# A softmax over sources whose score is made by ScalarE and GpSimd, with per-tile counts stored once

### Which function is being tuned?

```python
# L2: softmax over the edges that share idx_i, messages summed into idx_j
si, sj = x @ a_i, x @ a_j
e = leaky_relu(si[idx_i] + sj[idx_j], negative_slope=0.01)
e_exp = exp(e - segment_max(e, idx_i)[idx_i])
alpha = e_exp / segment_sum(e_exp, idx_i)[idx_i]
m = x + x @ W
out = gelu(segment_sum(alpha[:, None] * m[idx_i], idx_j))
```

### What was edited?

`turn_counts` makes the counts as uint16 first, stores them as `plain_counts`, and converts them to fp32 in a second pass. `attend_to_sources` loads `plain_counts` without differencing. Its score, before one VectorE pass `max(sj + shift, 0.01 sj)`, is now `Relu(0.99 sj + shift)` on ScalarE followed by an add of `0.01 sj` on GpSimd; the gap has two buffers, and the counts four.

```diff
+        plain_counts = dram("plain_counts", (T, P, NP), u16)
...
+            short = open_l0[:, 6 * NP:7 * NP].bitcast(u16).rearrange("p (z s) -> p z s", z=2)
...
                 @block.sync
                 def _(sp):
+                    def load(t):
+                        sp.dma_start(running[:, t % 4, :], running_counts[t]).then_inc(loaded[t % 4], 16)
+                    for t in range(3):
+                        load(t)
                     for t in range(T):
-                        if t >= 4:
-                            sp.wait_ge(counted, t - 2)
-                        sp.dma_start(running[:, t % 4, :], running_counts[t]).then_inc(loaded[t % 4], 16)
+                        sp.wait_ge(plain, t + 1)
+                        sp.dma_start(plain_counts[t], short[:, t % 2, :]).then_inc(plain_stored[t % 2], 16)
+                        if t + 3 < T:
+                            load(t + 3)
+                    sp.wait_ge(plain_stored[0], 16 * ((T + 1) // 2))
+                    sp.wait_ge(plain_stored[1], 16 * (T // 2))
 
                 @block.vector
                 def _(dve):
                     for t in range(T):
                         dve.wait_ge(loaded[t % 4], 16 * (t // 4 + 1))
                         if t >= 2:
+                            dve.wait_ge(plain_stored[t % 2], 16 * (t // 2))
+                        if t:
+                            dve.tensor_tensor(short[:, t % 2, :], running[:, t % 4, :], running[:, (t - 1) % 4, :], ALU.subtract)
+                        else:
+                            dve.tensor_copy(short[:, 0, :], running[:, 0, :])
+                        dve.drain().then_inc(plain, 1)
+                        if t >= 2:
                             dve.wait_ge(turned, G * (t - 1))
-                        if t:
-                            dve.tensor_tensor(counts[:, t % 2, :], running[:, t % 4, :], running[:, (t - 1) % 4, :],
-                                              ALU.subtract)
-                        else:
-                            dve.tensor_copy(counts[:, 0, :], running[:, 0, :])
+                        dve.tensor_copy(counts[:, t % 2, :], short[:, t % 2, :])
                         dve.drain().then_inc(counted, 1)
 
...
+            counts = open_l2[:, 2 * NP:4 * NP].bitcast(u16).rearrange("p (z s) -> p z s", z=4)
+            gap = open_l2[:, 4 * NP:6 * NP].rearrange("p (z s) -> p z s", z=2)
+            score = open_l2[:, 6 * NP:9 * NP].rearrange("p (z s) -> p z s", z=3)
...
                 @block.sync
                 def _(sp):
                     for t in range(T):
-                        if t >= 3:
-                            sp.wait_ge(counted, t - 1)
-                        sp.dma_start(running[:, t % 3, :], running_counts[t]).then_inc(loaded[t % 3], 16)
+                        if t >= 4:
+                            sp.wait_ge(divided, t - 3)
+                        sp.dma_start(counts[:, t % 4, :], plain_counts[t]).then_inc(loaded[t % 4], 16)
 
                 @block.scalar
                 def _(act):
                     def find_absent(t):
-                        act.wait_ge(counted, t + 1)
-                        act.activation(gap, counts[:, t % 2, :], ACT.Relu, bias=big_bias, scale=-BIG)
+                        act.wait_ge(loaded[t % 4], 16 * (t // 4 + 1))
+                        if t >= 2:
+                            act.wait_ge(peaked, t - 1)
+                        act.activation(gap[:, t % 2, :], counts[:, t % 4, :], ACT.Relu, bias=big_bias, scale=-BIG)
                         act.drain().then_inc(absent, 1)
-                    act.wait_ge(scored, 1)
+                    def bend(t):
+                        if t >= 3:
+                            act.wait_ge(summed, t - 2)
+                        act.activation(score[:, t % 3, :], sj_row, ACT.Relu, bias=shift[:, t:t + 1], scale=0.99)
+                        act.drain().then_inc(bent, 1)
+                    act.wait_ge(ready, 1)
+                    bend(0)
                     find_absent(0)
+                    bend(1)
+                    find_absent(1)
                     for t in range(T):
                         act.wait_ge(peaked, t + 1)
                         act.activation(score[:, t % 3, :], score[:, t % 3, :], ACT.Exp, bias=less_peak[:, t:t + 1])
                         act.drain().then_inc(raised, 1)
-                        if t + 1 < T:
-                            find_absent(t + 1)
+                        if t + 2 < T:
+                            bend(t + 2)
+                            find_absent(t + 2)
                     act.wait_ge(summed, T)
                     act.activation(summed_rows, psf[:, 0:NP], ACT.Gelu)
                     act.drain().then_inc(active, 1)
 
+                @block.gpsimd
+                def _(pool):
+                    for t in range(T):
+                        pool.wait_ge(bent, t + 1)
+                        pool.tensor_tensor(score[:, t % 3, :], score[:, t % 3, :], sj_slope_row, ALU.add)
+                        pool.drain().then_inc(scored, 1)
+
                 @block.vector
                 def _(dve):
-                    def count(t):
-                        dve.wait_ge(loaded[t % 3], 16 * (t // 3 + 1))
-                        if t:
-                            dve.tensor_tensor(counts[:, t % 2, :], running[:, t % 3, :], running[:, (t - 1) % 3, :],
-                                              ALU.subtract)
-                        else:
-                            dve.tensor_copy(counts[:, 0, :], running[:, 0, :])
-                        dve.drain().then_inc(counted, 1)
-
                     def find_peak(t):
-                        if t >= 3:
-                            dve.wait_ge(summed, t - 2)
-                        dve.scalar_tensor_tensor(score[:, t % 3, :], sj_row, shift[:, t:t + 1], sj_slope_row, ALU.add, ALU.max)
-                        dve.drain()
+                        at = slice(t, t + 1)
                         dve.wait_ge(absent, t + 1)
-                        dve.tensor_tensor_reduce(score[:, t % 3, :], score[:, t % 3, :], gap, 1.0, -BIG, ALU.subtract, ALU.max,
-                                                 peak[:, t:t + 1])
-                        dve.drain()
-                        dve.tensor_scalar(less_peak[:, t:t + 1], peak[:, t:t + 1], -1.0, None, ALU.mult)
+                        dve.wait_ge(scored, t + 1)
+                        dve.tensor_tensor_reduce(score[:, t % 3, :], score[:, t % 3, :], gap[:, t % 2, :], 1.0, -BIG,
+                                                 ALU.subtract, ALU.max, peak[:, at])
+                        dve.drain()
+                        dve.tensor_scalar(less_peak[:, at], peak[:, at], -1.0, None, ALU.mult)
                         dve.drain().then_inc(peaked, 1)
                     dve.memset(big_bias, BIG)
                     dve.tensor_scalar(shift.unsqueeze(2), si, 0.99, None, ALU.mult)
-                    dve.drain().then_inc(scored, 1)
-                    count(0)
+                    dve.drain().then_inc(ready, 1)
                     find_peak(0)
-                    count(1)
                     for t in range(T):
                         if t + 1 < T:
                             find_peak(t + 1)
                         dve.wait_ge(raised, t + 1)
-                        dve.scalar_tensor_tensor(score[:, t % 3, :], score[:, t % 3, :], 1.0, counts[:, t % 2, :],
+                        dve.scalar_tensor_tensor(score[:, t % 3, :], score[:, t % 3, :], 1.0, counts[:, t % 4, :],
                                                  ALU.mult, ALU.mult, accum_out=total[:, t:t + 1])
                         dve.drain()
                         dve.tensor_tensor(total[:, t:t + 1], total[:, t:t + 1], isolated[:, t:t + 1], ALU.add)
@@ -1484,8 +1500,6 @@
                         dve.drain()
                         dve.tensor_scalar(messages[:, t, :], messages[:, t, :], total[:, t:t + 1], None, ALU.mult)
                         dve.drain().then_inc(divided, 1)
-                        if t + 2 < T:
-                            count(t + 2)
```

More of the change, by code:

```diff
@@ L1267, in turn_counts @@
         def turn_counts():
-            (st, block, (loaded0, loaded1, loaded2, loaded3, counted, turned, kept, stored0, stored1)) = stage(
-                "loaded0", "loaded1", "loaded2", "loaded3", "counted", "turned", "kept", "stored_even", "stored_odd")
+            (st, block, (loaded0, loaded1, loaded2, loaded3, plain, plain_stored0, plain_stored1, counted, turned, kept,
+                         stored0, stored1)) = stage(
+                "loaded0", "loaded1", "loaded2", "loaded3", "plain", "plain_stored_even", "plain_stored_odd", "counted",
+                "turned", "kept", "stored_even", "stored_odd")
+            plain_stored = [plain_stored0, plain_stored1]
             loaded, stored = [loaded0, loaded1, loaded2, loaded3], [stored0, stored1]
@@ L1402, in attend_to_sources @@
         def attend_to_sources(si, messages, sj_row, sj_slope_row, isolated):
```

(37 more changed lines are left out.)

### What did one profiled run look like?

One profiled execution on the slowest core, in us unless ns is written; L12 is line 12 of the kernel. 1 busy time (PEld: TensorE's weight loads), 2 busy tenths in 40 slices (PEclk: granted clock), 3 DMA queues, 4 the chain that ended last, 5 costly groups with the idle time before them and its releaser, 6 DMA issues. The chain is left out here.

```text
span 5643.1 us, 68316 instructions
## 1 busy us (share of the span) xinstructions
PE 3196.0 (57%) x21570; PEld 2171.2 (38%) x21571; DVE 3105.3 (55%) x3912; ACT 1259.6 (22%) x1216; POOL 1916.5 (34%) x1826
## 2 busy tenths in 40 slices
PE   1143427778787849959388910734546526365262
PEld 1133323333335424444277810622226525255152
DVE  5822216656566142141355488869966667366673
ACT  2421110100015322212133311014425400054000
POOL 0077760000000000000077765300007777367774
PEclk9955558989899979979788855976775568555595
DMA  0000010000008414304166623712108647487374
GB/s 18 1 2 2 2 26 26 23 23 29 23 29 262 163 39 148 120 1 146 42 176 168 172 83 71 217 34 71 60 20 223 184 125 227 84 221 192 117 232 99
DMA packets 296619, 550.29 MB, mean 98 GB/s; under 512 B 57227, under 2 KB 119621, under 8 KB 295717
## 3 DMA queue, kind: packets, MB, share of 16 engines
q10 hardware_dynamic: 136144, 202.18, 13.3%
q1 hardware_dynamic: 102324, 255.71, 12.8%
q0 software_dynamic: 57920, 89.35, 7.9%
HBM read 400.61 MB, written 146.45 MB: 97 GB/s over the span
## 5 line engine op out<-in xcount | busy, mean ns | idle before, releaser
L651 POOL DMA_INDIRECT arena<-row_table,idx_Dsrc x896 | 935.8, 1044 | 1042.4 <-DMA row_table<-arena 722.6
L651 POOL DMA_INDIRECT arena<-rel_h_table,idx_DsrcT x448 | 497.7, 1111 | 2115.7 <-DMA rel_h_table<-arena 1951.7
L1241 PE MATMUL ps<-arena 128*128 128x512 bf16 (+1 forms) x3136 | 677.4, 378 | 162.8 <-issue 88.7
L775 PE MATMUL ps<-arena 128*128 128x100 bf16 x6720 | 492.1, 256 | 247.3 <-DVEq L804 233.7
L1215 DVE TENSOR_SCALAR arena<-arena,src_of 128x3200 bf16<-128x3200 int16 x448 | 441.4, 1049 | 328.8 <-PE ps L1241 324.8
L904 PE MATMUL ps<-rhsf,onehot 128*128 128x128 f32 x2688 | 420.4, 307 | 271.7 <-DVEq L889 265.1
L775 PEld LDWEIGHTS ps<-arena 128*128 128x128 bf16 x6720 | 461.4, 126 | 259.7 <-DVEq L804 243.2
L522 POOL DMA_INDIRECT edges_by_dst<-recst,posidx x416 | 421.7, 1014 | 401.2 <-DVEq L467 270.6
L1241 PEld LDWEIGHTS ps<-arena 128*128 128x128 bf16 x3136 | 298.0, 102 | 542.4 <-issue 273.4
L904 PEld LDWEIGHTS ps<-rhsf,onehot 128*128 128x128 f32 x2688 | 360.8, 209 | 333.5 <-issue 330.1
L1398 PE MATMUL ps<-arena 128*128 128x512 f32 (+1 forms) x1050 | 410.4, 554 | 75.3 <-ACTq L1387 70.5
(11 more groups left out here) (314 smaller groups left out, 4874.1 us busy)
## 6 DMA issues: line engine op xcount, KB each, us to landing
arena<-lo_rows ACTq DMA_DIRECT2D x168, 512.0 KB, 6.5
row_spill<-arena SPq DMA_DIRECT2D x336, 256.0 KB, 4.1
arena<-row_spill ACTq DMA_DIRECT2D x336, 256.0 KB, 3.8
arena<-turned_counts SPq DMA_DIRECT2D x100, 800.0 KB, 4.5
arena<-running_counts SPq DMA_DIRECT2D x50, 800.0 KB, 6.6
running_counts<-arena SPq DMA_DIRECT2D x25, 800.0 KB
turned_counts<-arena ACTq DMA_DIRECT2D x12, 1600.0 KB, 11.6
arena<-row_table,idx_Dsrc POOLq DMA_INDIRECT x896
```

The costliest lines, as they stand in the source:

```text
L651: pool.indirect_dma_start(ring[:, j, u, :], None, table, bass.IndirectOffsetOnAxis(index[:, b:b + 1], 0)).then_inc(gathered[j], 16)
L775: mm = pe.matmul(o, xm_r[r][:, z, u * P:(u + 1) * P], other3[r][:, k], start=r == 0 and k == 0, stop=r == R - 1 and k == 2)
L1241: mm = pe.matmul(psf[:, a:a + n], dst_hot[:, z, :], src_hot[:, z, a:a + n], start=False, stop=True, skip_group_check=True)
```

### How long did it take before?

| what | before |
|---|---|
| median of the runs | 5640.48 us |
| profiled execution, its own time | 5645.29 us |
| its span in the profile | 5643.1 us |
| granted TensorE clock, mean | 0.746 |
| busy share: TensorE, VectorE, ScalarE, GpSimd | 57%, 55%, 22%, 34% |
| turning stage: first load issued, next stage's first matmul | 1710.52 us, 1855.59 us |
| turning stage: start to start of L1292, steady | 3.5 to 5.6 us |
| softmax stage: first and last start of L1460 | 3812.0 us, 4142.3 us |
| softmax stage: two successive starts of L1463 | 3923.09 us, 3937.02 us |
| softmax stage: L1451, differencing (VectorE) | 1.82 us a tile |
| softmax stage: L1497, TensorE's 14 matmuls of a tile | 8.0 to 8.4 us |
| first aggregation: the same 14 matmuls at granted clock 1.00 | 350 in 137 us |
| GpSimd, shortest operations (L195, L197) | 0.12 us |

### What happened to the run time?

New time over old: 1.0192, so slower.

The changed kernel takes 5746.49 us (median of 4 runs, 5745.27 to 5747.87) against 5638.16 us before: ratio 1.0192, 95% interval 1.0174 to 1.0209, 108 us slower. The profiled execution took 5747.87 us, its span is 5746.0 us, and the granted clock is 0.744 (0.746 before).

What follows compares the result with a forecast made beforehand. Transfers bound the turning stage; the softmax, before set by VectorE, is bound by the score-buffer ring or the exclusion: 5640 + 47 - 16 = 5671 us without exclusion, 5640 + 47 + 17 = 5704 us with it; stated 5698 us, 5668 to 5720.

Steps and rivals of the forecast that it cites:

- The turning stage: Stage of turn_counts, taken as limited by transfers: the added 20.48 MB store costs 49.5 us, counted as +47 us.
- the stage's present edges: Turning stage: edges kept as they were, with which the store's 49.5 us was counted as +47 us.
- VectorE's second pass: Turning stage: VectorE's added pass over the counts was said to stay under ScalarE's copies; no separate time given.
- GpSimd's add: Softmax score: select at 1.3 ns per element gives 4.3 us for 3200; with a second input, estimated 7 us.
- The exclusion of GpSimd's add and VectorE's two-input passes: Softmax rival, 65%: the two engines' passes cannot overlap, so a tile takes 14.6 us, a loss of 17 us.
- Then a tile takes 7 + 3.49 + 3.49 + 0.6 = 14.6 us: Softmax, 65% rival: add, two large VectorE passes and 0.6 us run one behind the other; loss of 17 us.
- the ring of three score buffers: Softmax: TensorE, ScalarE, GpSimd and VectorE share three score buffers, (8 + 3 + 8.5 + x)/2, 13.3 us per tile, gain 16 us.
- the prediction's sum with the exclusion: Whole kernel: 5640 + 47 + 17 = 5704 us, called the likelier sum.
- the case without the exclusion: Whole kernel: softmax at 13.3 us per tile, gaining 16 us; 5640 + 47 - 16 = 5671 us.
- The way to a faster kernel: Softmax: 4.3 us add, no exclusion, TensorE 5.4 us give 10.6 us per tile, -83 + 47, 5604 us; faster 0.05.

### Why was the prediction wrong: direction right, both sizes too small?

The prediction said 5698 us, 5668 to 5720; the kernel takes 5746.49 us, 108 us above before and outside the range. The main cause of the outcome is twofold, and each half was shown by a run: moving the score to ScalarE and GpSimd costs 101 us against leaving it on VectorE (softmax stage 423.9 us; 322.9 us with only the score pass put back), which is more than the 48 us that the saved differencing gives; and the added store lengthens the turning stage by about 55 us (203.6 us; 149.0 us with only the store left out, 145.1 us before).

**The turning stage: the mechanism held, the size was 11.5 us short.** The prediction read the stage as bound by transfers, counted 49.5 us of DMA time for the store from an equal kind of store elsewhere, and forecast +47 us. The DMA work did grow, by 46 us, from 128 to some 174 us (share of the sixteen engines times length), a little less than counted. The mis-sized term is "the stage's present edges", the time in which the DMA engines are not busy. The forecast left it at what it was, some 17 us (12% of 145 us); it rose to 31 us (15% of 204 us), so that the stage grew by 58.5 us. The stores of the transposed counts now landed after 19.0 us in place of 11.6, and ScalarE waited 71.6 us for a free one of its two buffers, where it had waited 14.0 us before. With a third buffer the DMA work was the same 174 us, its share rose from 0.85 to 0.95, and the stage fell to 183.3 us. Had the forecast kept the share in place of the edges, 49.5 / 0.88 = 56 us, it would have been near. VectorE's second pass was said to be hidden; with only the store left out, the stage was 4 us longer than before, about as much as the same stage varies from trace to trace (200.8 to 204.6 us with the store).

**GpSimd's add: right, on a thin basis.** A 128-element select gave 4.3 us for 3200 elements; the step from there to 7 us, for a second input, had no row behind it. The add took 6.97 us wherever nothing held it up. The Trainium skill, GPSIMD Engine Reference, "Elementwise — side-by-side cycle accounting", gives 4497 ns for a `tensor_tensor` add of 2048 fp32 elements, 2.20 ns per element; the 6.97 us for 3200 elements here, 2.18 ns per element, agree with it.

**The exclusion of GpSimd's add and VectorE's two-input passes, given 65%: right.** VectorE's weighted sum, 3.49 us before, took 9.5 to 9.8 us wherever an add had begun just before it, and 3.49 us in all cases once both large VectorE passes read one tensor in place of two; the stage then fell from 423.9 to 360.2 us. The Trainium skill, SBUF — State Buffer, "Who interferes with whom", says that a VectorE instruction with two SBUF inputs contends with a GpSimd instruction that reads SBUF, and that the one that issues later is blocked fully. The traces agree, down to a 128x1 operation that took 6.71 us instead of 0.16 (with four score buffers).

**The step that failed in the softmax: "Then a tile takes 7 + 3.49 + 3.49 + 0.6 = 14.6 us".** The prediction had two limits and let them compete. One was the ring of three score buffers: a buffer is free for the next score only when TensorE has summed it, and going round takes 13.3 us per tile without the exclusion. The other was the exclusion, the add and VectorE's two large passes one behind the other, 14.6 us. The larger of two limits is the answer only when the wait of one is not a part of the other. Here an add whose result nobody needs yet starts just ahead of VectorE's sum and holds it for 6.3 us; the sum is itself a link of the ring; TensorE, ScalarE's Relu pass and the next add wait behind it. Two tiles take 7.0 (TensorE) + 3.1 (Relu) + 7.2 (add) + 3.8 (peak) + 9.8 (sum, with its wait) + 0.9 = 31.8 us, and a pair with that TensorE time measured 31.9. TensorE's clock is in the ring as well: every other pair had a sum of 8.16 us at a granted clock of 0.69, not 7.03 us at 0.80, and took 33.0 us, which makes 16.2 us a tile in the mean. (In the kernel before, TensorE's sum varied from 7.15 to 8.7 us, more widely than the 8.0 to 8.4 us of the table, and VectorE alone set the pace.)

Each limit relaxed alone bears this out. With four score buffers a tile took 14.9 us (the stage 392.9 us), the exclusion's 14.6 with 0.9 in place of 0.6 us of small operations. With both large VectorE passes reading one tensor a tile took 13.7 us (the stage 360.2 us), near the ring's 13.3.

The forecast for the softmax stage was +17 us, measured were +53.1. Against the prediction's sum with the exclusion, 5704 us, the kernel is 42 us slower: 36 us from the softmax and 11.5 from the turning stage, less some 5 us by which the rest came out shorter. The stated 5698 us lay 6 us lower still, towards the case without the exclusion.

**The way to a faster kernel,** a 4.3 us add, no exclusion and TensorE at 5.4 us, had none of its conditions: the add took 6.97 us, the exclusion held, and the TensorE sum that the ring waits for took 7.0 to 8.2 us (the other sum of a pair, at granted clock 1.00, took 5.64 us).

What stays open: what TensorE's clock and the order of ScalarE's passes are worth by themselves was not tried. The softmax was not timed with both limits lifted, nor the kernel before with a third buffer for its transposed counts, so what the added store would cost a stage with three is not known.

### What carries over to other kernels?

Before moving work from VectorE to GpSimd, count VectorE's passes with two tensor inputs in the same stretch and add the GpSimd time to theirs, as if it ran on the same engine: here a 3.55 us pass became a 6.97 us add, and with four score buffers the tile was just this sum, 14.9 us. Where such a wait falls on a link of a ring of buffers, put it into the ring's sum; don't take the larger of the two. And weigh a transfer that is added to a stage full of transfers against what it saves. Here the DMA share was 0.88, and 46 us of DMA work cost the stage about 55 us with two buffers in flight; the 48 us of VectorE that it saved later made it no more than a draw (ratio 1.0004 with the score left on VectorE).

### What did the runs show of the hardware that was not expected?

- The exclusion holds a tiny operation as it holds a large one. With four score buffers, a 128x1 VectorE operation with two tensor inputs took 6.71 us against 0.16 us while a 128x3200 GpSimd add was pending or running. With the large passes reading one tensor, all within one add, a 128x1 operation with one input took 0.15 us and a 128x3200 reduction 3.49 us, and the 128x1 operation with two inputs ended only with the add.
- The wait is within the record. Neither engine's idle time shows it: VectorE's sum is written as 9.80 us, GpSimd's add as 8.2 us (6.97 us free). The second and third adds of the stage, issued as a two-input peak pass began, are written as 10.2 us, which is 6.97 + 3.2. Busy shares of both engines rise with it, without more work done.
- The same 61.4 MB ran at 302 GB/s with two buffers for the transposed counts and at 336 GB/s with three; the sixteen engines' busy time was 173 and 174 us.
